# The third stage's weight loads, issued one per convolution group instead of all at once

## The edit

The ten loads are taken out of the burst at conv >= 24. The five of W1 are issued at conv >= 12, 13, 14, 15, 16, the five of W2 at conv >= 17 to 21, each behind a wait of POOL's own, and all ahead of the clearing of WF[3] in POOL's program. Two assertions say that the tiles lie in the room freed by then. Nothing else differs; who consumes the weights, and when, is as before.

```diff
+ROOM_W = (12, 17)
...
+        assert at <= XB + ROOM_W[0] * NN * CG
+        assert all(at + (q + 1) * HID <= XB + (ROOM_W[1] + q) * NN * CG for q in range(GROUPS))
...
             pool.wait_ge(conv, ROOM[THIRD])
             pool.memset(WF[2], 0.0).then_inc(blank, 1)
+            for q in range(GROUPS):
+                pool.wait_ge(conv, ROOM_W[0] + q)
+                pool.dma_start(w1w[0:RP1, q, :], w1[q * 3 * RP1:(q + 1) * 3 * RP1, :]
+                               .rearrange("(p r) c -> p (r c)", r=3)).then_inc(ld_w, 16)
+            for q in range(GROUPS):
+                pool.wait_ge(conv, ROOM_W[1] + q)
+                pool.dma_start(w2w[0:RP2, q, :], w2[q * RP2:(q + 1) * RP2, :]).then_inc(ld_w, 16)
             pool.wait_ge(conv, ROOM[FOURTH])
             pool.memset(WF[3], 0.0).then_inc(blank, 1)
-            pool.wait_ge(conv, ROOM[FOURTH] + 1)
-            for q in range(GROUPS):
-                pool.dma_start(w1w[0:RP1, q, :], w1[q * 3 * RP1:(q + 1) * 3 * RP1, :]
-                               .rearrange("(p r) c -> p (r c)", r=3)).then_inc(ld_w, 16)
-                pool.dma_start(w2w[0:RP2, q, :], w2[q * RP2:(q + 1) * RP2, :]).then_inc(ld_w, 16)
```

## The computation

```python
# x (16, 192, 32, 32) f32; conv weight (192, 1, 7, 7); W1 (768, 192), W2 (192, 768)
w_sym = 0.25 * (sum of the four 90-degree rotations of weight)
x = x + depthwise_conv7x7(layernorm_over_channels(x), w_sym)
t = tokens(x)                       # (16, 1024, 192)
def bitlinear(x, W, b):             # weights binarized in 5 groups of rows
    for g in range(5): Wb[g] = sign(W[g] - mean(W[g]))       # rows left over stay zero
    y = x @ Wb.T + b
    return quantized in 5 groups of 3 batches, by each group's largest |y|   # batch 15 gives zero
h = gelu(bitlinear(layernorm(t), W1, b1))
out = t + bitlinear(h, W2, b2)
```

## The kernel as it stood

| | us |
|---|---|
| median of 3 runs | 635.79 |
| the runs | 635.36, 638.39, 635.79 |
| span of the profiled execution | 636.4 |
| PE busy | 504.6 (79% of the span) |
| DVE busy | 457.2 (72%) |
| ACT busy | 382.7 (60%) |
| POOL busy | 216.1 (34%) |

### Its profile

One profiled execution on the slowest core, in us unless ns is written; L12 is line 12 of the kernel. 1 busy time (PEld: TensorE's weight loads), 2 busy tenths in 40 slices (PEclk: granted clock), 3 DMA queues, 4 the chain that ended last, 5 costly groups with the idle time before them and its releaser, 6 DMA issues.

```text
span 636.4 us, 9847 instructions
## 1 busy us (share of the span) xinstructions
PE 504.6 (79%) x3552; PEld 355.1 (56%) x3552; DVE 457.2 (72%) x1041; ACT 382.7 (60%) x598; POOL 216.1 (34%) x221
## 2 busy tenths in 40 slices
PE   3347348999799987668699899989998999768683
PEld 3346348999799974233345445545564565435452
DVE  7989841222259987977899788897988688665655
ACT  2798920000001355457999799969997798857730
POOL 4000100000300003210486556574848357534430
PEclk9777769999989997789899899989999899979998
DMA  7997225656955639800111001231133333512355
GB/s 221 298 349 205 79 78 165 165 163 172 223 140 142 183 113 396 289 1 1 56 45 51 25 1 41 66 95 49 54 96 101 95 104 100 174 60 90 100 150 173
DMA packets 55280, 81.29 MB, mean 128 GB/s; under 512 B 7361, under 2 KB 39105, under 8 KB 55232
## 3 DMA queue, kind: packets, MB, share of 16 engines
q1 hardware_dynamic: 39616, 68.28, 35.0%
q10 hardware_dynamic: 15136, 11.22, 6.3%
q0 software_dynamic: 480, 1.17, 0.9%
HBM read 53.12 MB, written 27.53 MB: 127 GB/s over the span
## 4 chain that ended last, share of the span: by engine, by line
PE 40%; ACT 23%; DVE 15%; DMA 12%; issue 5%; SPq 3%; ACTq 1%; DVEq 0%
PE bank L972 16%; ACT arena L566 7%; ACT arena L560 6%; DMA arena<-kz_d 5%; PE bank L1054 5%; DMA arena<-x 5%; DVE am L844 5%; PE bank L1064 3%; PE bank L1022 3%; PE bank L1024 2%; PE bank L1023 2%; ACT arena L573 2%; ACT arena L482 2%; PE bank L995 2%; DMA arena<-park_d 2%
## 5 line engine op out<-in xcount | busy, mean ns | idle before, releaser
L435 POOL TENSOR_TENSOR arena<-arena 128x512 f16<-128x512 f32 x159 | 183.2, 1190 | 142.7 <-DVE arena L831 108.6
L560 ACT ACTIVATE arena<-bank,b1s 128x512 f32<-128x512 f32 x180 | 124.7, 703 | 51.7 <-PE bank L1024 51.3
L972 PE MATMUL bank<-arena 128*128 128x112 f32 (+1 forms) x1152 | 135.3, 281 | 21.8 <-ACT arena L482 12.4
L972 PEld LDWEIGHTS bank<-arena 128*128 128x128 f32 x1152 | 133.8, 197 | 22.9 <-ACT arena L482 12.7
L1054 PE MATMUL bank<-arena 128*128 128x512 f16 x360 | 107.7, 394 | 1.7 <-ACT arena L584 1.7
L566 ACT ACTIVATE arena<-arena,gm 128x1024 f32<-128x1024 f32 x90 | 102.7, 1163 | 8.0 <-DVE gm L866 8.0
L844 DVE TENSOR_REDUCE am<-arena 128x1 f32<-128x3072 f32 x30 | 100.3, 3345 | 2.3 <-ACT arena L560 2.3
L750 DVE TENSOR_TENSOR arena<-bank,arena 128x512 f32<-128x512 f32 x48 | 33.2, 692 | 81.2 <-PE bank L972 81.1
L1022 PE MATMUL bank<-arena 128*128 128x512 f16 x180 | 72.0, 400 | 22.6 <-DVE arena L824 11.3
L497 ACT ACTIVATE arena<-arena,wmean 51x576 f16<-51x576 f32 (+1 forms) x10 | 8.6, 856 | 129.2 <-DVE wmean L724 116.4
L1023 PE MATMUL bank<-arena 128*128 128x512 f16 x180 | 71.7, 398 | 0.0
(11 more groups left out here) (118 smaller groups left out, 684.8 us busy)
## 6 DMA issues: line engine op xcount, KB each, us to landing
arena<-park_d SPq DMA_DIRECT2D x44, 384.0 KB, 3.5
arena<-kz_d SPq DMA_DIRECT2D x100, 112.0 KB, 2.9
arena<-kz_d ACTq DMA_DIRECT2D x92, 112.0 KB, 3.3
park_d<-arena SPq DMA_DIRECT2D x6, 1536.0 KB, 14.5
arena<-x SPq DMA_DIRECT2D x8, 1024.0 KB, 8.9
out<-arena SPq DMA_DIRECT2D x32, 256.0 KB, 2.0
kz_d<-arena SPq DMA_DIRECT2D x8, 672.0 KB, 10.8
arena<-x SPq DMA_DIRECT2D x16, 256.0 KB, 9.4
```

Source lines behind the costliest of these rows:

```text
L435: last = pool.tensor_tensor(out=low_half(u, m, m + 1), in0=yslot(u)[:, 2 * m:2 * m + 2, :], in1=hib(u, m, m + 1), op=ALU.subtract)
L560: act.activation(yslot(s)[:, 2 * m:2 * m + 2, :], m1p[c % 2][:, :].rearrange("p (h n) -> p h n", h=2), ACT.Identity, bias=b1s[:, m:m + 1], ...
L972: last = t.matmul(ps[:, :, lo:hi], WB[BUFS[g]][:, 1 - db, c, :], xn[:, :, lo + db:hi + db], start=(db == 0), stop=(db == -1))
```

## On the chip

The edit saved 1.0% of the run time.

| | before | after |
|---|---|---|
| median of 4 runs each | 636.62 | 628.81 |
| lowest to highest | 635.36 to 638.39 | 628.38 to 630.82 |
| span of the profiled execution | 636.4 | 626.7 |

The ratio (changed kernel to kernel before) is 0.9897, 95% interval 0.9859 to 0.9935, so 4 to 9 us faster, around 6.6 of 636.6. Forecast was 6.3, to 629.5 us. A repeat in six runs against 16 of the kernel before gave 0.9869 (0.9834 to 0.9904).

The account below looks back on a forecast made before the run. PE was taken to bound the kernel, losing 7.0 us at group 28. The terms -7.0 + 0.58 + 0.1 = -6.3 us, from a median of 635.8, gave 629.5 us, range 627.6 to 633.0.

Parts of the forecast that it names:

- The mechanism: Ahead of group 28: the burst's 5.8 us of engine time delays band loads; spread, they land in 3 to 4 us.
- D: Rival at group 28: its load is late for a reason of its own; no change, 635.8 us; chance 0.04.
- C: Rival at the ten groups with weight loads: each band load 3.4 us later than usual, 644 us; chance 0.04.
- The sign that I had named for C: Band loads of groups 14 to 23 landing after 5.4 us would show C.
- B: Rival at group 23 or near: small waits bring the clock down, costing 2.72 us, total 632.7 us; chance 0.09.
- 1.00 from 92 us on: Convolution: granted clock expected at 1.00 from 92 us to the end of the stage in the changed profile.
- The term of -7.0: At group 28: removing the burst saves 4.28 us of wait and 2.72 us of lower clock, -7.0 us.
- 0.58 per weight load: Groups with an added load: each weight load makes a band load 0.58 us later, between 0 and 0.8.
- +0.58 at group 23: At group 23, with nothing in hand, the lateness becomes new wait, +0.58 us; groups 17 and 18 add 0.1.
- Nothing late next at 28, POOL and the consumers cost nothing: Group 28's load has 8.0 us for 4.5; POOL's idle time hides 7 us of issues; DVE has over 20 us.
- The base of the sum: Whole kernel: the profiled execution, 636.4 us, taken as 0.6 us above the runs' median of 635.8.
- Stage 3 unchanged: Behind the convolution: time from the last group's addition to the end unchanged, all starting 6.3 us earlier.

Follow-up runs that it names:

- no_loads: Changed kernel without the ten weight loads and DVE's wait for them: median 628.45 us, ratio 0.9878 to the kernel before.
- burst_21: Changed kernel with all ten weight loads in one burst again, at conv >= 21: ratio 0.9996 to the kernel before.
- the third profile: Kernel before, no edit, profiled a third time: group 28's wait 1.24 us, addition of group 11 to 47 in 103.4 us.
- late_pairs: Kernel before with its burst split into two weight loads per group at conv >= 24 to 28: ratio 0.9948.
- third_queue: sums_24 plus POOL instead of ACT issuing the last of four band loads for groups 2 to 4: 627.47 us, ratio 0.9859 to the kernel before.
- before_again: Kernel before, no edit, profiled a second time: group 28's wait 3.73 us, addition of group 11 to 47 in 106.5 us.
- sums_24: Changed kernel with DVE's weight sums behind groups 24 to 28 instead of 28 to 32: ratio 0.9890 to the kernel before.

## Looking back

### Why the prediction was right, and where not

**The mechanism** was right: the burst made group 28's band loads late, 11.5 us from issue, and spreading it brings them back to 3.5. The runs separate this from its rivals: without the burst there is no wait (no_loads), with the burst elsewhere the wait goes there (burst_21). D is out. C is out: no band load of groups 14 to 23 was 3.4 us later than usual; the largest lateness, 6.1 us in a single group of one profile, is 2.0 above the usual. The sign that I had named for C was put too low: loads of two and three of these groups landed after 5.4 us in two of three profiles of the changed kernel (up to 6.1), and that is not the lateness of all ten that C had priced. B is out in three profiles: new waits of 0.16 to 0.96 us brought no fall, the granted clock is 1.00 from 109 to 230 us in each. The sign "1.00 from 92 us on" failed ahead of that, at group 4, where the clock falls in the kernel before too, in three of four profiles.

**The term of -7.0** was the right reading of the one profile and mis-sized as a mean: over four profiles it is 5.0. Of the 2.0 us too much, 1.2 are the wait (3.09 on average, not 4.28) and 0.8 what comes with it (1.9, not 2.72), so the step at fault is the one that took both sizes of one execution for those of every execution. With 1.24 us of wait there is no fall, with 3.09 a part of it. And "the other 2.72 are the clock" holds 0.2 us of restart, which the third profile pays with the clock up.

**0.58 per weight load, and +0.58 at group 23.** The size was near: 0.65 to 0.9 later. Its consequence was put at the wrong place: group 23's wait of 0.44 doesn't come every time. It is there in three of four profiles of the kernel before, 1.01 in one of them, and in one of three of the changed kernel. In the changed kernel the new waits stand at 18 and 22 (0.53 us in all), at 17 (1.18), and at 18 and 23 (1.95). The sum of 0.68 for new waits against a measured 0.5 to 2.0 is low, as the hand of 0.8 to 1.3 us does not cover a band load that is late by itself and meets a weight load. Such loads, 1.5 to 2.3 us later than the 4.1, occur without any weight load near: at groups 12 and 23 in the same three of four profiles of the kernel before, at neither in the fourth and in no_loads. Whether it happens changes from execution to execution, but hardly where. In every profile of the two kernels and of no_loads, a 16 KB packet of the queue q8 (instruction) takes 0.9 to 1.2 us of one engine at 124 to 126, at 138 to 142.5 and at 154 to 157 us, when the last band loads of group 12, of 17 or 18, and of 23 are in flight:

```profile
q8 instruction: 1, 0.02, 2.9%
```

(kernel before, first profile, 138 to 140 us). The large new latenesses of the changed kernel are at just these groups: 17 in one profile, 18 and 23 in another. That the packet makes them late is a guess: it is there too where no load is late, and no run moves it.

**The queue's time.** 0.58 of engine time per load came from the burst. Spread, the same 480 packets take 0.6% of 626.7 us, 3.8 us, so 0.38 each (14.2% of 18.7 us for seven of them says the same). So a packet took 1.5 times as long in that burst; the other three profiles of the kernel before have 5.1 to 5.4 us for the ten. The estimate of 0.27 from the rate in the Trainium skill (DMA: Bandwidth & Descriptors, anatomy of a GpSimd DMA) is under both.

**Nothing late next at 28, POOL and the consumers cost nothing**: all held. Lateness there is 4.0 to 4.2 of 8.0, WF[3] is cleared at 156.70, and the wait for the sums is 1.4 us as before. What I had not weighed is how much DVE's condition for all ten loads constrains: late_pairs lost over half of what it lost there.

**The base of the sum** was wrong. The changed kernel's run list has 628.53 us for the execution with the span 626.7, so 1.8 us lie around the span. By that the profiled execution of the kernel before is the run of 638.39, 2.6 us above its median, and not 0.6. It was a slow sample in just the term that I read. So the forecast came within 0.7 us of the median with one term 2.0 too large and the share of the gain that the convolution doesn't explain left out; part of that closeness is luck. The low end of the range is a slip too: 635.8 - 7.0 - 1.6 is 627.2, not 627.6.

**Stage 3 unchanged**: it took 2.65 us less in the first pair. These are the same instructions, 2125 matmuls in 390 us each; kernel before (from 242 us), changed kernel, and third_queue (from 235 us):

```profile
242.00:632.00 390.00, 327.51 (x2125) 181.63 (x2123) 310.89 (x522) 300.28 (x431) 195.70 (x184) 0.94 0.29 93
```

```profile
235.00:625.00 390.00, 324.99 (x2125) 181.05 (x2123) 310.86 (x522) 300.13 (x431) 195.36 (x183) 0.95 0.29 95
```

```profile
235.00:625.00 390.00, 329.68 (x2125) 182.94 (x2123) 309.40 (x520) 299.90 (x431) 195.42 (x183) 0.94 0.28 91
```

PE runs the same matmuls, 325.0 us at a clock of 0.95, 327.5 and 329.7 at 0.94, so the clock is what differs as far as these rows tell; and third_queue, which has the change in it, has the longest stage 3 of all, 405.5 us. Over the other profiles without the burst it is 399.9 to 402.8, over those with it 401.4 to 402.8. A share of the gain from where the clock's changes happen to fall in stage 3 is thus neither shown nor excluded: three profiles of the changed kernel average 400.6, four of the kernel before 402.1. The convolution explains 4.5 us on average; the ratios say 6.6 and 8.3, with intervals from 4 to 11. **That difference stays open.**

### What to carry to other kernels

A burst of transfers that nobody needs yet is paid by those that are needed now; find the groups in which the DMA engines have time free, and put one transfer in each, as long as the engines' share stays below one (0.83 here was cheap, 1.01 was not) and the lateness that it adds below the hand of the ring of buffers it meets. Before moving a transfer later or in pairs, look at who waits for the last of them, too. And read a wait of several us that hangs on a race between queues from more than one profile: its size here varied from 1.2 to 4.3 us, and what came with it from 0.2 to 2.75.

### What the runs showed that I had not expected

- The length of a wait alone does not decide whether the clock falls. Ahead of group 4 it fell after 1.88 us (before_again, addition 6.30 us behind the one ahead) and 1.83 us (sums_24, 5.96), and did not after 1.98 us (no_loads, 4.88). A fall there cost 1.5 to 1.9 us with the restart (before_again 1.74, sums_24 1.45, the changed kernel's first profile 1.85); without a fall it is 0.22.
- The prediction had left the level open between 1.72 and 4.28 us. Of the waits ahead of group 4, in all fourteen profiles, those of 1.72 us and less left the clock up and those of 1.83 and more brought it down, but for the one of 1.98.
- The same ten loads take 3.8 us of engine time spread and 5.1 to 5.8 in a burst.
- The engine that a row names as the one that ended a wait can be a wrong one: late_pairs' 0.74 us "<-DVE" was a band load.
- A weight load alone lands 3.1 us after its issue (125.79 to 128.86), in the burst up to 10.0. In the burst the last weight load and group 28's last band load landed together, at 174.5 and 174.2 us: neither queue went first. This agrees with the rule of the Trainium skill that the engines take turns between queues (DMA: Bandwidth & Descriptors, queues, rings and completion order), though no run here shows the turns themselves; the price that I had hung on it, 3.4 us per load, did not come.
